# Attention sweep: the sums of hi and lo parts on VectorE straight out of PSUM, one operation of the joining per step, logits loaded in four pieces

### What is the reference?

```python
h = (x_tan @ W.T).reshape(n, H, D)                 # n = 8192, H = 4, D = 32
e_l = jnp.einsum('nhd,hd->nh', h, a_l)
e_r = jnp.einsum('nhd,hd->nh', h, a_r)
logits = e_l[:, None, :] + e_r[None, :, :]
logits = jax.nn.leaky_relu(logits, negative_slope=0.2)
adj_hat = adj + jnp.eye(n, dtype=adj.dtype)
mask = (adj_hat > 0)[:, :, None]
logits = jnp.where(mask, logits, NEG_INF)
attn = jax.nn.softmax(logits, axis=1)
out = jnp.einsum('ijh,jhd->ihd', attn, h).reshape(n, -1)
out = out + bias
out = jax.nn.silu(out)
return expmap0(out, C_CURV)
```

### What does the change do?

ScalarE no longer copies the sums out of PSUM. VectorE does it with a reduction that adds the hi and the lo part in the same pass, at step 1 of the next run instead of step 2, so that `sums` has half the size and the add in SBUF goes. The other operations of joining stand in five steps (3, 5, 7, 9, 11) instead of in bunches (5 to 8), and the three of a finished window move to 14, 19 and 24. VectorE works out two of the four sides in 8 of 32 steps instead of 14, and all along only when no mask is left to make, not from the start of the last window. The ring of `sel` has four places, that of the masks two more. The logits of the next run come in four loads of 256 KB in steps 5, 11, 17 and 23 instead of one of 1024 KB in step 0.

```diff
--- before.py
+++ after.py
@@ -39,7 +39,7 @@
 MASKS_BEFORE = 33
-MASK_RING = MASKS_BEFORE + 35
+MASK_RING = MASKS_BEFORE + 37
 ONE = 0x38
@@ -492,20 +492,22 @@
-def sides_on_vector(k, last_window):
-    both = last_window or k in BOTH_STEPS
+def sides_on_vector(k, masks_made):
+    both = masks_made or k in BOTH_STEPS
     return tuple(hh * ST + ST - 1 for hh in range(HP)) if both else ((HP - 1) * ST + ST - 1,)
-BOTH_STEPS = (1, 3, 5, 7, 10, 12, 14, 17, 19, 21, 23, 26, 28, 30)
+BOTH_STEPS = (13, 15, 18, 20, 23, 25, 28, 30)
 SIDE_RING = 3
-SEL_RING = 3
-
-TAKE_AT = 2
-SUM_AT = (5, 6, 7, 8)
-
-ROWS_AT = (9, 13, 18)
-TANH_AT, SQUARE_AT = 11, 16
+SEL_RING = 4
+
+TAKE_AT = 1
+SUM_AT = (3, 5, 7, 9, 11)
+
+ROWS_AT = (14, 19, 24)
+TANH_AT, SQUARE_AT = 16, 21
+
+LEFT_AT = (5, 11, 17, 23)
 def attention_sweep(nc, N, masks, mask, vals, bias, left_t, att_d, square, right, scale01, ident):
@@ -519,6 +521,8 @@
     TOTAL = RUNS * STEPS
     HC = 4 * DV
     COLS = HP * HC + HP * 2 * DV
+    PARTS = COLS // (2 * DV)
+    PIECES = len(LEFT_AT)
     with ExitStack() as ctx:
         s = Scope(nc, ctx, "att")
@@ -526,7 +530,7 @@
         side = s.sb("side", [P, SIDE_RING, HP, ST, WB], I8)
         sel = s.sb("sel", [P, SEL_RING, HP, ST, WB], U8)
         neg_right = s.sb("neg_right", [P, STEPS, H])
-        sums = s.sb("sums", [P, WT, COLS])
+        sums = s.sb("sums", [P, WT, PARTS, DV])
         rec = s.sb("rec", [P, WT, HP])
         att = s.sb("att", [P, WT, C])
         arow = s.sb("arow", [P, C])
@@ -551,10 +555,11 @@
         att_out = s.sem("att_out")
-        tanh = sums[:, :, :].rearrange("p t x -> p (t x)")[:, 0:WT * C].rearrange("p (t c) -> p t c", c=C)
-        by_head = sums[:, :, 0:HP * HC].rearrange("p t (h g s d) -> p t h g s d", h=HP, g=2, s=2)
-        whole = sums[:, :, HP * HC:COLS].rearrange("p t (h s d) -> p t h s d", h=HP, s=2)
-        all_parts = sums[:, :, :].rearrange("p t (q s d) -> p t q s d", s=2, d=DV)
+        tanh = sums[:, :, :, :].rearrange("p t q d -> p (t q d)")[:, 0:WT * C].rearrange("p (t c) -> p t c", c=C)
+        by_head = sums[:, :, 0:2 * HP, :].rearrange("p t (h g) d -> p t h g d", h=HP)
+        whole = sums[:, :, 2 * HP:PARTS, :]
+
+        parts = ps[:, :, 0:COLS].rearrange("p t (q s d) -> p t q d s", s=2, d=DV)
         def steps():
@@ -573,13 +578,16 @@
         with nc.Block() as block:
             @block.sync
             def _(sp):
-                def load_left(run):
+                def load_left(run, piece):
                     if run >= 2:
                         sp.wait_ge(sel_ready, (run - 1) * STEPS)
                     pair, w = run % PAIRS, run // PAIRS
-                    rows = left_t[pair * HP:(pair + 1) * HP, w * WB:(w + 1) * WB]
-                    sp.dma_start(left[:, run % 2, :, :], rows.partition_broadcast(P)).then_inc(left_in[run % 2], 16)
+                    hh, half = piece // 2, piece % 2
+                    first = w * WB + half * WB // 2
+                    rows = left_t[pair * HP + hh, first:first + WB // 2]
+                    sp.dma_start(left[:, run % 2, hh, half * WB // 2:(half + 1) * WB // 2], rows.partition_broadcast(P)
+                                 ).then_inc(left_in[run % 2], 16)
                 def store_rows(w):
                     sp.wait_ge(silu_ready, w + 1)
@@ -587,10 +595,11 @@
                                  ).then_inc(att_out, 16)
                 sp.dma_start(arow[:, :], bias.partition_broadcast(P)).then_inc(arow_in, 16)
-                load_left(0)
+                for piece in range(PIECES):
+                    load_left(0, piece)
                 for run, w, pair, k, step in steps():
-                    if k == 0 and run + 1 < RUNS:
-                        load_left(run + 1)
+                    if k in LEFT_AT and run + 1 < RUNS:
+                        load_left(run + 1, LEFT_AT.index(k))
                     T = MASKS_BEFORE + step + ADJ_RING - 1
                     if T < masks.total:
                         masks.load(sp, T)
@@ -601,16 +610,6 @@
             @block.scalar
             def _(act):
-                def take_sums(run):
-
-                    if run > 0:
-                        act.wait_ge(summed, run)
-                    if run >= PAIRS and run % PAIRS == 0:
-                        act.wait_ge(reduced, run // PAIRS)
-                    for t in range(WT):
-                        act.wait_ge(block_done, run * WT + t + 1)
-                        nc.scalar.activation(sums[:, t, :], ps[:, t, 0:COLS], ACT.Copy).then_inc(taken, 1)
-
                 def take_tanh(w):
                     act.wait_ge(att_ready, w + 1)
                     nc.scalar.activation(tanh, att[:, :, :], ACT.Tanh, scale=0.5).then_inc(tanh_done, 1)
@@ -624,21 +623,18 @@
                         act.wait_ge(sel_ready, step - SIDE_RING + 1)
                     if k == 0:
-                        act.wait_ge(left_in[run % 2], 16 * (run // 2 + 1))
+                        act.wait_ge(left_in[run % 2], 16 * PIECES * (run // 2 + 1))
                     for j in range(HP * ST):
-                        if j not in sides_on_vector(k, w == NW - 1):
+                        if j not in sides_on_vector(k, MASKS_BEFORE + step >= masks.total):
                             hh, t = j // ST, k * ST + j % ST
                             h = pair * HP + hh
                             op = nc.scalar.activation(side[:, step % SIDE_RING, hh, j % ST, :], left[:, run % 2, hh, :],
                                                       ACT.Sign, bias=right[:, t, h:h + 1])
                     op.then_inc(side_act, 1)
-                    if run > 0 and k == TAKE_AT:
-                        take_sums(run - 1)
                     if w > 0 and pair == 0 and k == TANH_AT:
                         take_tanh(w - 1)
                     if w > 0 and pair == 0 and k == SQUARE_AT:
                         take_squares(w - 1)
-                take_sums(RUNS - 1)
                 take_tanh(NW - 1)
                 take_squares(NW - 1)
@@ -647,27 +643,37 @@
                 side32 = side[:, :, :, :, :].rearrange("p u h t i -> p u h (t i)").bitcast(UINT32)
                 sel32 = sel[:, :, :, :, :].rearrange("p u h t i -> p u h (t i)").bitcast(UINT32)
                 own_sides = 0
-                OPS = 6
+                OPS = 5
+
+                def take_sums(run):
+
+                    if run > 0:
+                        dve.wait_ge(summed, run)
+                    if run >= PAIRS and run % PAIRS == 0:
+                        dve.wait_ge(reduced, run // PAIRS)
+                    for t in range(WT):
+                        dve.wait_ge(block_done, run * WT + t + 1)
+                        nc.vector.tensor_reduce(sums[:, t, :, :], parts[:, t, :, :, :], AX.X,
+                                                ALU.add).then_inc(taken, 1)
                 def put_together(run, stage):
                     w, pair = run // PAIRS, run % PAIRS
-                    link = Chain(dve, chain_dve, run * OPS + (0, 1, 4, 6)[stage])
+                    link = Chain(dve, chain_dve, run * OPS + stage)
                     heads = slice(pair * HP, (pair + 1) * HP)
                     rows = [scale01[:, w * WT:(w + 1) * WT, g, heads].unsqueeze(3).to_broadcast([P, WT, HP, DV])
                             for g in range(2)]
-                    below, above = by_head[:, :, :, 0, 0, :], whole[:, :, :, 0, :]
+                    below, above = by_head[:, :, :, 0, :], whole
                     if stage == 0:
                         dve.wait_ge(taken, (run + 1) * WT)
-                        link(nc.vector.tensor_tensor(all_parts[:, :, :, 0, :], all_parts[:, :, :, 0, :],
-                                                     all_parts[:, :, :, 1, :], ALU.add))
+                        link(nc.vector.tensor_tensor(above, above, by_head[:, :, :, 1, :], ALU.subtract))
                     if stage == 1:
-                        link(nc.vector.tensor_tensor(above, above, by_head[:, :, :, 1, 0, :], ALU.subtract))
                         link(nc.vector.tensor_tensor(above, above, rows[0], ALU.mult))
+                    if stage == 2:
                         link(nc.vector.tensor_tensor(below, below, rows[1], ALU.mult))
-                    if stage == 2:
+                    if stage == 3:
                         link(nc.vector.tensor_tensor(above, above, below, ALU.add))
+                    if stage == 4:
                         link(nc.vector.reciprocal(rec[:, :, :], above[:, :, :, D]))
-                    if stage == 3:
                         if pair == 0 and w > 0:
                             dve.wait_ge(att_out, 16 * w)
@@ -698,8 +704,8 @@
                 def work_out_sides(run, k, step):
                     nonlocal own_sides
                     if k == 0:
-                        dve.wait_ge(left_in[run % 2], 16 * (run // 2 + 1))
-                    for j in sides_on_vector(k, run // PAIRS == NW - 1):
```

(5 more changed lines are left out.)

### What does the profiler show before the change?

How to read it: one execution, slowest core, us unless ns; L and a number is a source line. 1 busy time by engine, 2 the same in 40 slices (tenths; PEclk the granted TensorE clock), 3 DMA queues, 4 the chain that set the end, 5 groups by cost and what they waited for, 6 DMA issues and landing times. The chain is left out here.

```text
span 2622.8 us, 65713 instructions; the slowest of 8 cores (2576.9 to 2622.8 us)
## 1 busy us (share of the span) xinstructions
PE 2254.4 (86%) x28207; PEld 1957.4 (75%) x28207; DVE 2285.9 (87%) x3596; ACT 1843.7 (70%) x2614; POOL 320.9 (12%) x343
## 2 busy tenths in 40 slices
PE   3539899899999998898898898893789999969999
PEld 2439889889898898898898898893656666644565
DVE  5779999999999999999899899995789999975355
ACT  1359899898898898898898886683556666643111
POOL 0000000000000000000000000000357777730000
PEclk9869999999999999999999999997589999989988
DMA  5446555565565665665655655403100000039400
GB/s 163 154 133 186 178 185 177 186 186 170 187 193 162 188 192 162 186 186 165 183 182 172 182 176 164 128 2 108 38 1 1 1 1 1 1 100 316 162 5 5
DMA packets 114605, 345.44 MB, mean 132 GB/s; under 512 B 11253, under 2 KB 21493, under 8 KB 114058
## 3 DMA queue, kind: packets, MB, share of 16 engines
q1 hardware_dynamic: 109946, 336.18, 41.8%
q10 hardware_dynamic: 4368, 5.06, 0.7%
HBM read 336.35 MB, written 4.85 MB: 130 GB/s over the span
## 5 line engine op out<-in xcount | busy, mean ns | idle before, releaser
L632 ACT ACTIVATE att_side<-att_left,gat_right 128x1024 int8<-128x1024 f32 x1276 | 1352.4, 1139 | 192.1 <-DVE att_sel L721 179.5
L740 PE MATMUL att_ps_v<-gat_vals,att_sel 128*128 128x132 f16 x16384 | 1155.5, 223 | 203.5 <-DVE att_sel L721 195.6
L740 PEld LDWEIGHTS att_ps_v<-gat_vals,att_sel 128*128 128x128 fp8e4 x16384 | 1006.8, 98 | 240.6 <-DVE att_sel L721 226.8
L748 PE MATMUL att_ps_v<-gat_vals,gat_mask 128*128 128x132 f16 x8192 | 707.1, 221 | 0.0
L721 DVE TENSOR_TENSOR att_sel<-att_side,gat_mask 128x1024 uint32<-128x1024 uint32 x512 | 627.1, 1225 | 19.4 <-ACT att_side L632 2.9
L705 DVE TENSOR_SCALAR att_side<-att_left,att_neg_right 128x1024 uint8<-128x1024 f32 x772 | 554.8, 747 | 10.1 <-DMA att_left<-left_t 10.1
L748 PEld LDWEIGHTS att_ps_v<-gat_vals,gat_mask 128*128 128x128 fp8e4 x8192 | 543.1, 97 | 0.0
L130 DVE TENSOR_SCALAR gat_mask<-gat_adjr 128x1024 uint8<-128x1024 f32 x512 | 351.7, 687 | 52.8 <-DMA gat_adjr<-in_adj_w_dram 50.6
L873 POOL MEMSET ssm_ident<- 128x128 f32 x1 | 0.2, 204 | 1806.3 <-POOLq L573 1806.3
L1255 DVE SCALAR_TENSOR_TENSOR scan_cv<-scan_raw,ssm_cw,scan_cv 128x512 f32<-128x512 f32 x144 | 149.2, 1036 | 10.8 <-ACT scan_raw L1173 8.9
L1653 ACT ACTIVATE gnn_th<-gnn_ps_h 128x512 f32<-128x512 f32 (+1 forms) x48 | 28.6, 595 | 120.3 <-PE gnn_ps_h L1858 120.3
(11 more groups left out here) (287 smaller groups left out, 2417.0 us busy)
## 6 DMA issues: line engine op xcount, KB each, us to landing
gat_adjr<-in_adj_w_dram SPq DMA_DIRECT2D x512, 512.0 KB, 3.8
gnn_adjr<-in_adj_own_dram SPq DMA_DIRECT2D x16, 2048.0 KB, 17.5
att_left<-left_t SPq DMA_DIRECT2D x16, 1024.0 KB, 9.8
att_d<-att_att SPq DMA_DIRECT2D x8, 512.0 KB, 6.2
gnn_w<-in_w_t_dram SPq DMA_DIRECT2D x2, 1364.0 KB
gnn_w<-in_w_t_dram SPq DMA_DIRECT2D x2, 512.0 KB
out_dram<-gnn_xo SPq DMA_DIRECT2D x2, 256.0 KB, 2.3
gnn_w<-in_w_t_dram SPq DMA_DIRECT2D x1, 340.0 KB
```

The lines of the kernel that those rows point to most:

```text
L632: op = nc.scalar.activation(side[:, step % SIDE_RING, hh, j % ST, :], left[:, run % 2, hh, :], ACT.Sign, bias=right[:, t, h:h + 1])
L740: nc.tensor.matmul(ps[:, b, hh * HC:(hh + 1) * HC], sel[:, step % SEL_RING, hh, i, b * P:(b + 1) * P].bitcast(F8), vals[:, k * ST + i, pai ...
L748: return nc.tensor.matmul(ps[:, b, HP * HC:COLS].rearrange("p (h x) -> p h x", h=HP), masks.place(mask, w * NT + t).squeeze(1)[:, b * P:(b ...
```

### What were the times without the change?

| | before |
|---|---|
| median of 3 runs (lowest, highest) | 2649.8 us (2630.26, 2680.23) |
| the profiled execution's own time | 2624.85 us |
| its span, slowest core (cores: 2576.9 to 2622.8) | 2622.8 us |
| first to last `sel` of the sweep (L721) | 172.3 to 1786.0 us |
| busy over the span: PE, DVE, ACT | 2254.4, 2285.9, 1843.7 us |
| idle of PE before L740 | 203.5 us, 195.6 of it until `att_sel` |
| one run on DVE: adding hi and lo (L661) | 1 of 1801 ns |
| one run on ACT: taking the sums (L612) | 8 of 491 ns |
| adjacency load, 512 KB: issue to landing | 3.8 us |
| load of the logits, 1024 KB: issue to landing | 9.8 us |
| the matmuls of one step at full clock (timeline) | 2.77 us |

### Faster or slower?

New time over old: 0.962, so faster.

| | before | after |
|---|---|---|
| median time (lowest, highest) of 4 runs each | 2640.0 us (2628.9, 2680.2) | 2536.9 us (2516.0, 2561.5) |
| ratio after / before, 95% interval | | 0.962, 0.951 to 0.973 |
| the profiled execution: its time, its span | 2624.85, 2622.8 us | 2534.79, 2533.1 us |
| first to last `sel`, median of the 8 cores | 1608.9 us | 1523.1 us |
| from the last `sel` to the end, by core | 810.4 to 838.7 us | 809.1 to 836.6 us |

The account below looks back on a forecast made before the run. VectorE was taken to set the pace in fourteen of the sweep's sixteen runs. Net -2.6 us a run there gives -36 us, the last window's first run about -11: -47 us of 2649.8, so 2602 us, range 2572 to 2638.

Parts of the forecast that it names:

- VectorE as the bound: Attention sweep: VectorE sets the pace in the first fourteen of sixteen runs, 3.18 us a step, 101.9 us a run.
- The transfer: Mask's wait for adjacency data behind the 1 MB logits load, 3.2 us each: loading in quarters saves 3.0 us a run.
- The work moved off VectorE: Sweep: six comparisons fewer on VectorE a run at 0.72 us, -4.3 us; 23 fewer in the last window's first run, -16.6 us.
- The reductions out of PSUM: VectorE, each run: eight new reductions of 396 elements at 0.48 us each, +3.9 us.
- the add of 1.8 us: VectorE, each run: the 1584-element add goes, -1.8 us.
- The give-back for ScalarE: Steps 0 to 12: ScalarE, now as slow as VectorE, returns 2.6 us a run; last window's first run keeps about 11 us.
- the first run of the last window: Both sides on VectorE before, 99% busy: 23 fewer save 16.6 us, of which ScalarE's load leaves about 11.
- the feared loss: Sweep: ScalarE with 88 sides becomes the bound; with dearer reductions and delayed masks, 104 us a run, about 2670 us.
- Ring and spacing: Longer ring of `sel` and spread joining operations in the sweep: the prediction has no term for them.

### Why the kernel got faster by more than was predicted

The main cause: VectorE sets the pace of the attention sweep, and the change took some 86 us out of its path, about half as waits for a transfer and half as work; the extra load on ScalarE fitted into slack that it had, where the prediction had charged 42 us for it. The sweep took 1608.9 us before and 1523.1 us after. On the slowest core of each profile VectorE's busy time in it fell by 44.9 us and its idle time by 45.6 us.

- **VectorE as the bound.** Right. It was busy for 1542.7 of 1613.7 us before and for 1497.8 of 1523.2 us after. Behind the first run its idle time before `sel` was some 0.03 us a step in both kernels (11.9 us in 1200 us, 11.3 us in 1100 us).
- **The transfer, forecast at 3.0 us a run.** Right, and slightly more. One 1 MB load of logits at step 0 made the adjacency rows late, and VectorE waited 36 to 59 us in all for them; on the slowest core 14 of these waits lay in the sweep, 48.6 us, one at step 2 of each run from the second to the fifteenth. With only this load split into four over the kernel before, the waits fell to 2 to 5 us, the sweep by 47.5 us, and the kernel to 0.976 (0.969 to 0.983) of its time. With one load put back into the changed kernel the sweep grew by 33.8 us.
- **The work moved off VectorE.** Right in kind. The forecast had six comparisons fewer a run at 0.72 us and 23 fewer in the first run of the last window; the price of a further one is 0.66 us, by the spacing on the timeline. Putting all 107 back cost 63.8 us of sweep and brought the kernel from 2536.9 to 2590.4 us.
- **The reductions out of PSUM, forecast at 0.48 us each.** Right: eight in 3.82 us. Against them stands the add of 1.8 us that went. By an estimate from these prices, VectorE gained 61 us of work and lost 29 us by the move of the sums, 32 us net; with the sums given back to ScalarE its busy time in the sweep was 29 us less. Page "VectorE: DVE Perf Modes" of the Trainium skill, section "The perf-mode tier table", has `tensor_reduce` at one element a cycle, whether in SBUF or PSUM. The trace agrees in that PSUM costs no more: 396 elements out of PSUM took 558 ns, 1024 out of SBUF 1210 ns, which is 1.04 ns for an element more.
- **The give-back for ScalarE.** This is the step that failed: a term of the right kind, sized at 42 us where 7 us came. The prediction reckoned 5.2 us less a run and 16.6 us less in the first run of the last window, 89 us in all, and then handed back 2.6 us a run and 5.6 us in that run, as ScalarE "is now as slow as VectorE" in steps 0 to 12. On the slowest cores the first run did get longer, from 90.1 to 92.9 us: it has no sums of an earlier run to take, so VectorE's own work is light there, and it waited for ScalarE's comparisons 12 times, 7.2 us in all. In the other runs the reductions and the joining fill the same steps: thirteen steps took 40.4 us in most of them, ScalarE's 39 comparisons at 1.045 us are 40.8 us, and VectorE shows no wait for a comparison. The 13 runs behind the first took 95.7 us on average against 101.8, 6.1 us less and not 2.6, and the first run of the last window 99.4 us against 114.5, 15.1 us less and not 11.
- **Why ScalarE had room.** The rows of the kernel before show it idle for 114.0 us in 1200 us, 9.7 us a run. By the prediction's prices the change gave it 6.4 - 3.2 = 3.2 us a run more and shortened the run by 5.2 us, which leaves 1.3 us; 1.5 us was measured. That the two agree so closely is partly luck: a comparison cost 1.045 and not 1.06 us, so that the load grew by 1.9 us, and the run became 6.5 us shorter, which leaves the same 1.3 us. That the three steps of comparisons kept ahead are what makes so small a slack enough was not tried.
- **That the feared loss exists** is shown by moving four more comparisons a run over to ScalarE: its idle time before its comparisons fell to 0.0 us, VectorE waited 53 us in 1100 us, and the sweep grew by 16 us, although VectorE was busy for some 40 us less. The same happened with the sums taken by ScalarE again (and the shorter rings that this needs): VectorE was busy for 29 us less and the sweep was still 8.3 us longer. The split that the change made lies right at the balance, 1.5 us a run from it.
- **Ring and spacing**, which the prediction counted as nothing, gave 7.7 us or less together.

What each part cost when it alone was undone (33.8, 63.8, 8.3 and 7.7 us) is no division of the 85.8 us: the move of the sums is a load for VectorE, and shows as a gain only where ScalarE has been given so many comparisons that it has no room for the sums.

The whole forecast of 2602 us was 65 us too high. In the sweep 47 us were forecast and 85.8 measured, which is 39 us; 10 us are the starting point, 2649.8 us over three runs and 2640.0 over four; the other 17 us lie outside the sweep. With the sweep's 85.8 us in the sum, from the same starting point, it gives 2564 us, so the give-back is the larger part of the miss and not all of it.

Page "ScalarE: Activation LUTs" of the Trainium skill, section "What ACT_TABLE_LOAD costs", gives an ACTIVATE with a bias per partition about 280 ns and 0.833 ns an element, of which neighbours overlap by some 93 ns. By these figures 1024 elements are an estimated 1133 ns alone and 1040 ns in a row. The traces agree: 1135 ns each in the changed kernel and 1138 ns before (1155 ns with the sums taken by ScalarE), and 1060.6 us busy for 1015 of them, 1.045 us. With 88 of them a run, ScalarE needs 92 us and about 1 us for the finished window, under the 95 us of VectorE.

The medians of the whole kernel fell by 103 us, 17 us more than the sweep. What that is, is not shown. The untouched stages behind the sweep took between 808 and 843 us in the profiles of all these kernels, with a median over the cores of 827.0 us before and 814.0 us after, one execution each. In the changed kernel's profile, from 2400 to 2500 us, core 7 had a granted TensorE clock of 0.81, core 0 of 1.00, and core 7 needed 836.6 us behind its last `sel`, core 0 809.1. Four runs each don't average that out; two variants with a sweep 8 us longer showed medians of 2524 us, 13 us below the changed kernel, within overlapping intervals.

### What carries over to other kernels?

Before an off-path engine's new load is priced, take its idle time per period from the group's row, and subtract what it gains and what the period loses. Here a rest of 1.5 us in 95 cost nothing in the regular runs and a negative one made it the new pace; look separately at a period in which the bounding engine has less to do, such as the first, where the load did cost 7 us. A wait that comes once a period and always at the same step is the mark of one large transfer queued ahead of a small one that recurs: splitting it and spreading the pieces gave 47.5 us here by itself, over half as much as the whole change. When stages behind the change scatter by 30 us, measure the change between two instructions that enclose it, on all cores.

### What did the runs show of the hardware that was not expected?

- A reduction that reads PSUM cost VectorE no more than the ones that read SBUF let expect: out of SBUF 32 elements took 177 to 186 ns and 1024 took 1210 ns, and between these two 396 would take an estimated 560 ns; out of PSUM they took 558 ns. The one reduction of 256 elements out of SBUF, read with a stride, took 589 ns and lies off that line.
- A comparison of 1024 fp32 elements with a scalar takes VectorE 747 ns and ScalarE 1136 ns, or 0.66 and 1.045 us from start to start in a row. So VectorE is the faster engine for it and yet gains by giving it away, since it is the one that has no slack.
- TensorE is not far from being the pace itself. On two cores of the changed kernel the mean granted clock in the sweep was 0.96 on core 4 against 0.98 on core 0, and their sweeps took 1532 us against 1523 on the other six. On both of them VectorE waited for TensorE before `sel` 11 times, 8.3 us in all, and on the others never:

```profile
  PE att_ps_v L757: 8.3, 11
```
